# Eight cores, one Mamba block and eight experts: z of chunk 0 moved into the front, B of six scans spread by TensorE, ScalarE's block for chunk 1 made two, the orders laid out anew

## The edit

- z of chunk 0 is computed right after the first projection, and ScalarE takes its silu straight from PSUM between the two silus of the convolution; the load of its weights now goes ahead of the broadcast of the convolution's taps.
- B of scans 4 and 5 of chunk 0, and of scans 0 and 1 of chunk 1, is spread by TensorE and copied by ScalarE too; with the first four scans that is six of chunk 0 and two of chunk 1. Their DMAs through DRAM fall away.
- ScalarE's work for chunk 1 amid the exponentials of chunk 0 was one block after scan 8 (silu, softplus); now silu stands after scan 7 and softplus after scan 11, with a table load more. The split of expert 2's weights moves, and those of experts 3 and 4 go among the exponentials of chunk 1.
- VectorE copies B and C to SBUF first and splits them from there. GpSimd adds the bias of the FFN ahead of the taps.
- TensorE's order in chunk 0 and the four tables are new. In `DVE_AT` scans 0 to 7 and reads 0 to 7 and the first addition of four states now stand ahead of the experts (before: scans 0 to 6, reads 0 to 5).

The core of the diff (the tables of TensorE and ScalarE, which are also new, and small changes of waits are left out):

```diff
@@ -34,31 +34,31 @@
...
-DVE_AT = {"scan 0": -10.5, "scan 1": -9.5, "scan 2": -7.5, "scan 3": -6.5, "read 0": -5.75, "read 1": -4.3333,
-          "scan 4": -4.1667, "read 2": -3.6667, "scan 5": -3.3333, "read 3": -2.5, "read 4": -0.75,
-          "scan 6": -0.5, "read 5": -0.25, "read 6": 0.2, "scan 7": 0.4, "read 7": 0.6, "scan 8": 0.8,
-          "read 8": 1.5, "scan 9": 2.25, "read 9": 2.5, "add_quad 0": 2.75, "scan 10": 3.5, "read 10": 4.3333,
-          "scan 11": 4.6667, "scan 12": 5.25, "read 11": 5.5, "scan 13": 5.75, "read 12": 6.5, "scan 14": 7.25,
-          "read 13": 7.5, "read 14": 7.75, "add_quad 1": 8.1667, "scan 15": 8.3333, "read 15": 8.5,
-          "add_quad 2": 8.6667, "add_quad 3": 8.8333, "gate": 9.5, "norm2": 10.5, "norm2_end": 11.5,
-          "norm3": 13.5, "norm3_end": 14.3333, "split_x": 14.6667, "norm4": 25.5, "norm4_end": 30.5}
...
+DVE_AT = {"scan 0": -10.5, "scan 1": -9.5, "read 0": -8.5, "scan 2": -7.6667, "read 1": -7.3333, "scan 3": -6.75,
+          "read 2": -6.5, "read 3": -6.25, "scan 4": -5.25, "scan 5": -4.25, "read 4": -3.6667,
+          "add_quad 0": -3.3333, "scan 6": -2.6667, "read 5": -2.3333, "scan 7": -1.5, "read 6": -0.6667,
+          "read 7": -0.3333, "scan 8": 0.5, "scan 9": 1.25, "read 8": 1.5, "read 9": 1.75, "scan 10": 2.5,
+          "scan 11": 3.5, "read 10": 4.25, "read 11": 4.5, "scan 12": 4.75, "scan 13": 5.3333, "read 12": 5.6667,
+          "read 13": 6.3333, "scan 14": 6.6667, "read 14": 7.5, "add_quad 1": 8.1667, "scan 15": 8.3333,
+          "read 15": 8.5, "add_quad 2": 8.6667, "add_quad 3": 8.8333, "gate": 9.5, "norm2": 10.5,
+          "norm2_end": 11.5, "norm3": 13.3333, "norm3_end": 13.6667, "split_x": 14.5, "norm4": 29.5,
+          "norm4_end": 30.5}
...
-POOL_AT = {"rsqrt 1 0": 3.5, "split_lo 3": 5.5, "rsqrt 2 0": 7.5, "split_lo 4": 8.5, "second 0": 9.5,
-           "first 0": 11.3333, "first 1": 11.6667, "first 2": 13.5, "second 1": 14.2, "split_lo 5": 14.4,
-           "second 2": 14.6, "first 3": 14.8, "split_lo 6": 15.0714, "split_down 0": 15.1429,
-           "split_down 1": 15.2143, "residuals": 15.2857, "rsqrt 1 1": 15.3571, "split_down 2": 15.4286,
-           "split_lo 7": 15.5, "split_down 3": 15.5714, "split_down 4": 15.6429, "split_down 5": 15.7143,
-           "split_down 6": 15.7857, "rsqrt 2 1": 15.8571, "split_down 7": 15.9286}
...
+POOL_AT = {"split_lo 2": 1.5, "split_lo 3": 2.5, "rsqrt 1 0": 4.5, "first 0": 6.5, "second 0": 7.5,
+           "rsqrt 2 0": 8.5, "first 1": 10.3333, "split_lo 4": 10.6667, "second 1": 12.5, "split_lo 5": 13.3333,
+           "first 2": 13.6667, "second 2": 14.5, "first 3": 15.0667, "split_lo 6": 15.1333, "split_down 0": 15.2,
+           "residuals": 15.2667, "rsqrt 1 1": 15.3333, "split_down 1": 15.4, "split_lo 7": 15.4667,
+           "split_down 2": 15.5333, "rsqrt 2 1": 15.6, "split_down 3": 15.6667, "split_down 4": 15.7333,
+           "split_down 5": 15.8, "split_down 6": 15.8667, "split_down 7": 15.9333}
...
 
             return (e - SPLITS.start // 2) % NE
 
+        def loads_of(q):
+
+            return len([k for k in range(B_SPREAD, q + 1) if k != NQ and k % B_RING == q % B_RING])
+
         def since(eng, s, value):
 
...
@@ -294,12 +298,12 @@
             sp.dma_start(win_sb[:, 0:DI], win[:, 0:DI]).then_inc(win_loaded, DMA)
             load_x(1)
             sp.dma_start(xproj_sb[:, :, :], xproj.rearrange("(t p) n -> p t n", p=P)).then_inc(xproj_loaded, DMA)
+            sp.dma_start(win_sb[:, DI:2 * DI], win[:, DI:2 * DI]).then_inc(winz_loaded, DMA)
             sp.dma_start(taps.rearrange("p k d -> p (k d)"), conv_rows.to_broadcast([P, TAPS * DI])).then_inc(taps_loaded, DMA)
-            sp.dma_start(win_sb[:, DI:2 * DI], win[:, DI:2 * DI]).then_inc(winz_loaded, DMA)
             for e in range(STAGE_RING):
                 load_expert(e)
             store_bc(0)
-            for q in range(2, B_RING):
+            for q in range(B_SPREAD, B_RING):
                 load_b(0, q)
             sp.dma_start(wout_sb[:, :, :], wout.rearrange("(t p) n -> p t n", p=P)).then_inc(tailw_loaded, DMA)
             sp.dma_start(w1_sb[:, :], w1).then_inc(tailw_loaded, DMA)
...
 
                 pe.wait_ge(xnT_ready, c + 1)
                 pe.wait_ge(winz_loaded, DMA)
-                if c == 0:
-                    pe.wait_ge(b_copied, 2)
-                else:
-                    pe.wait_ge(bc_ready, NCH)
-                    pe.wait_ge(bc_rows[1], 1)
+                if c:
+                    pe.wait_ge(b_copied, B_SPREAD + 1)
                 for t in range(NT):
-                    last = mm(ps_m[:, tile(t)], win_sb[:, DI + t * P:DI + (t + 1) * P],
+                    last = mm((ps_b, ps_m)[c][:, tile(t)], win_sb[:, DI + t * P:DI + (t + 1) * P],
                               xnT[:, c, TAPS - 1:], start=True, stop=True)
                 last.then_inc(z_done, 1)
...
-            def spread_b(q):
-
-                pe.wait_ge(bc_ready, 1)
-                if q == 1:
-                    pe.wait_ge(bc_rows[0], 1)
-                spread((ps_b, ps_m)[q], 0, 2 * q, b_spread)
+            def spread_b(c, q):
+
+                pe.wait_ge(bc_ready, c + 1)
+                if c:
+                    pe.wait_ge(dt_ready, NT * NCH)
+                elif q == 0:
+                    pe.wait_ge(sz_ready, 1)
+                elif q == 1:
+                    pe.wait_ge(dt_ready, NT)
+                spread((ps_b, ps_y, ps_m)[q] if c == 0 else ps_m, c, 2 * q, b_spread)
...
             wake(5, ps_y)
             for t in range(NT):
                 x_in(t)
+            z(0)
+            wake(4, ps_y)
             dt_first(0)
             x_proj(0, 0)
             dt_first(1)
             x_proj(0, 1)
             turn1(1)
-            spread_b(0)
+            spread_b(0, 0)
             spread_c(0, 0)
-            spread_b(1)
+            spread_b(0, 1)
+            spread_b(0, 2)
             spread_c(0, 1)
-            z(0)
+            conv()
             for q in range(NQ):
-                sum_y(q)
                 if q + 2 < NQ:
                     spread_c(0, q + 2)
+                sum_y(q)
+                if q == -1:
+                    conv()
                 if q == 0:
-                    conv()
-                if q == 1:
-                    dt_second()
-                if q == 2:
                     for k in range(NT):
                         x_proj(1, k)
+                if q == 2:
+                    dt_second()
+                if q == 4:
+                    spread_b(1, 0)
                 if q == 5:
                     z(1)
 
             out_proj(0, ps_g[0])
             spread_c(1, 0)
             spread_c(1, 1)
-            pe.wait_ge(z_copied, NCH)
+            pe.wait_ge(z_copied, 1)
...
@@ -668,19 +678,20 @@
                 act.wait_ge(xi_done, NT)
                 fn(sg[:, 0, tile(1)], ps_u[1][:, 0:L], ACT.Copy, scale=col("conv_w", 2 * TAPS - 1)).then_inc(tap_made, 1)
 
-            def copy_z(c):
-                act.wait_ge(z_done, c + 1)
-                fn(sz[:, c, :], ps_m[:, :], ACT.Copy).then_inc(z_copied, 1)
+            def copy_z():
+                act.wait_ge(z_done, NCH)
+                fn(sz[:, 1, :], ps_m[:, :], ACT.Copy).then_inc(z_copied, 1)
 
             def silu_z(c):
-                act.wait_ge(z_copied, c + 1)
-                fn(sz[:, c, :], sz[:, c, :], ACT.Silu).then_inc(sz_ready, 1)
+                if c:
+                    act.wait_ge(z_copied, 1)
+                else:
+                    act.wait_ge(z_done, 1)
+                fn(sz[:, c, :], sz[:, c, :] if c else ps_b[:, :], ACT.Silu).then_inc(sz_ready, 1)
 
             def softplus(c):
...
@@ -706,14 +717,16 @@
                     last = fn(dst, dt[:, c, t * L + 1:(t + 1) * L], ACT.Exp, scale=a_neg[:, t, n:n + 1])
                 last.then_inc(dA_ready, 1)
 
-            def copy_b(q):
-
-                if q == 0:
+            def copy_b(c, q):
+
+                if c == 0 and q == 0:
                     act.wait_ge(w_first, 1)
                     fn(b_rep[:, 0, L:2 * L], ps_b[:, L:2 * L], ACT.Copy).then_inc(b_copied, 1)
                 else:
-                    act.wait_ge(b_spread, 2)
-                    fn(b_rep[:, 1, :], ps_m[:, :], ACT.Copy).then_inc(b_copied, 1)
+                    act.wait_ge(b_spread, c * B_SPREAD + q + 1)
+                    if c:
+                        act.wait_ge(w_ready, 2 * (NQ - B_RING) + 1)
+                    fn(b_rep[:, q, :], (ps_m if c else (ps_b, ps_y, ps_m)[q])[:, :], ACT.Copy).then_inc(b_copied, 1)
 
             def high_bc():
 
...
@@ -789,34 +802,39 @@
             evac1(0)
             first_tap()
             take_wdt()
-            for t in range(NT):
-                diag(t)
-            for t in range(NT):
-                silu_x(0, t)
+            diag(0)
+            silu_x(0, 0)
+            silu_z(0)
+            silu_x(0, 1)
             softplus(0)
             for n in range(NS):
                 exps(0, n)
```

(101 more changed lines are left out.)

## What the kernel has to compute

```python
xz = layernorm(x) @ in_proj_w.T;  xi, z = split(xz)          # 256 channels each
xc = silu(causal_conv4(xi) + conv_b)
dt_r, B, C = split(xc @ x_proj_w.T, [8, 24])                 # 16 states
dt = softplus(dt_r @ dt_proj_w.T + dt_proj_b)
h[t] = exp(dt[t] * A) * h[t-1] + dt[t] * B[t] * xc[t]        # for each of 16 states
y = (sum_n h[t, n] * C[t, n] + D * xc) * silu(z)
x1 = x + y @ out_proj_w.T
x2 = x1 + relu(layernorm2(x1) @ ffn_w1.T + ffn_b1) @ ffn_w2.T + ffn_b2
x = layernorm(x + x2)
for e in range(8):
    acc += (silu(x @ Wg[e]) * (x @ Wu[e])) @ Wd[e]           # 128 -> 512 -> 128
out = layernorm(x + acc)
```

## Where the time went without the edit

| | us |
|---|---|
| median of 3 runs (172.07 to 173.99) | 173.07 |
| the profiled execution, its own time | 170.97 |
| its span, first to last instruction of the slowest core | 169.2 |
| busy in it: TensorE matmul, VectorE, GpSimd, ScalarE | 139.2, 125.7, 105.7, 87.1 |
| first scan of chunk 0 starts | 17.95 |
| gate of chunk 0 starts | 55.41 |
| first expert matmul starts | 73.83 |

### One profiled run, no edit

One profiled execution on the slowest core, in us unless ns is written; L12 is line 12 of the kernel. 1 busy time (PEld: TensorE's weight loads), 2 busy tenths in 40 slices (PEclk: granted clock), 3 DMA queues, 4 the chain that ended last, 5 costly groups with the idle time before them and its releaser, 6 DMA issues.

```text
span 169.2 us, 2620 instructions; the slowest of 8 cores (164.5 to 169.2 us)
## 1 busy us (share of the span) xinstructions
PE 139.2 (82%) x861; PEld 114.1 (67%) x861; DVE 125.7 (74%) x210; ACT 87.1 (51%) x165; POOL 105.7 (62%) x83
## 2 busy tenths in 40 slices
PE   7748699599584788399799598899979999999980
PEld 5536465464332667289697496587869999999980
DVE  2396893969996999999999997873167655676642
ACT  4367993989489992012321111807733665555520
POOL 1554629999977999999999994694970030010001
PEclk9978999789999999959999999999999999999998
DMA  5894295369439991074000000000000000000011
GB/s 111 142 252 165 50 196 171 92 146 256 136 51 215 271 200 70 16 180 120 0 6 0 0 0 0 0 4 0 0 0 4 2 0 0 4 0 2 4 31 31
DMA packets 11693, 12.37 MB, mean 73 GB/s; under 512 B 1240, under 2 KB 7576, under 8 KB 11680
## 3 DMA queue, kind: packets, MB, share of 16 engines
q1 hardware_dynamic: 11376, 12.09, 29.2%
q10 hardware_dynamic: 304, 0.11, 0.4%
HBM read 11.87 MB, written 0.33 MB: 72 GB/s over the span
## 4 chain that ended last, share of the span: by engine, by line
POOL 42%; issue 16%; PE 13%; DVE 2%; ACT 1%; POOLq 1%; DVEq 0%; ACTq 0%
POOL state L1158 20%; POOL w_lo L1183 8%; POOL state L1165 6%; POOL wd_lo L1190 5%; PE ps_m L533 1%; POOL rstd L1134 1%; PE ps_g L509 1%; PE ps_g L505 1%; PE ps_u L509 1%; PE ps_u L506 1%; PE ps_g L506 1%; PE ps_u L505 1%; PE ps_m L535 1%; PE ps_m L534 1%; DVE state L927 1%
## 5 line engine op out<-in xcount | busy, mean ns | idle before, releaser
L1158 POOL TENSOR_TENSOR state<-u,b_rep 128x512 f32<-128x512 f32 x31 | 48.7, 1591 | 6.8 <-DMA b_rep<-bc_dram 5.4
L764 ACT ACTIVATE sg<-ps_g 128x512 f32<-128x512 f32 x32 | 19.1, 597 | 46.5 <-PE ps_g L509 45.2
L1024 DVE TENSOR_TENSOR hm<-sg,ps_u 128x512 f32<-128x512 f32 x32 | 21.8, 680 | 16.4 <-PE ps_u L509 11.3
L927 DVE TENSOR_TENSOR_SCAN state<-dA,state 128x512 f32<-128x512 f32 x16 | 26.9, 1680 | 2.7 <-POOL state L1158 2.7
L1134 POOL TENSOR_TENSOR rstd<-ve,minus_half 128x2 f32<-128x2 f32 x8 | 5.6, 696 | 30.8 <-DVE ve L856 30.3
L505 PE MATMUL ps_g<-x_hi,w_lo 128*128 128x256 f32 x64 | 20.6, 322 | 3.4 <-DVE hm L1024 3.0
L1183 POOL TENSOR_TENSOR w_lo<-w_stage,w_hi 128x1024 fp32r<-128x1024 f32 x8 | 21.1, 2636 | 3.5 <-ACT w_hi L752 3.5
L1190 POOL TENSOR_TENSOR wd_lo<-w_down,wd_hi 128x512 fp32r<-128x512 f32 x8 | 10.7, 1358 | 13.8 <-ACT wd_hi L758 13.8
L451 PE MATMUL ps_y<-state,ident 128*128 128x512 f32 x32 | 15.8, 612 | 3.5 <-DVE state L935 3.5
L509 PE MATMUL ps_g<-x_lo,w_hi 128*128 128x256 f32 x64 | 18.1, 283 | 0.0
L506 PE MATMUL ps_g<-x_hi,w_hi 128*128 128x256 f32 x64 | 18.0, 282 | 0.0
(11 more groups left out here) (170 smaller groups left out, 341.7 us busy)
## 6 DMA issues: line engine op xcount, KB each, us to landing
b_rep<-bc_dram SPq DMA_DIRECT2D x14, 256.0 KB, 6.1
w_stage<-wg SPq DMA_DIRECT2D x8, 256.0 KB, 5.8
w_stage<-wu SPq DMA_DIRECT2D x8, 256.0 KB, 6.3
w_down<-wd SPq DMA_DIRECT2D x8, 256.0 KB, 8.0
state<-conv_rows SPq DMA_DIRECT2D x1, 512.0 KB, 7.7
w_sb<-w SPq DMA_DIRECT2D x2, 256.0 KB, 7.0
xf<-x SPq DMA_DIRECT2D x2, 128.0 KB, 3.7
win_sb<-win SPq DMA_DIRECT2D x2, 128.0 KB, 6.5
```

What stands on the lines that cost most here:

```text
L764: fn(sg[:, p % 2, :], ps_g[p % 2][:, :], ACT.Silu).then_inc(silu_ready, 1)
L927: nc.vector.tensor_tensor_scan(state[:, n, :], decay, state[:, n, :], 0.0, ALU.mult, ALU.add).then_inc(scanned, 1)
L1024: tt(hm[:, p % 2, :], sg[:, p % 2, :], ps_u[p % 2][:, :], ALU.mult).then_inc(hm_ready, 1)
L1158: tt(both(state[:, n, :]), both(u[:, c, :]), twice(b_rep[:, q % B_RING, tile(n % 2)]), ALU.mult).then_inc(w_ready, 1)
```

## Forecast, written ahead of the run

The prediction took chunk 0's scans as bound by VectorE, idle there only for its feeders. 1 us at the experts' start plus 3 beside them, minus 0.3 in front, is 3.7 off 173.07: 169.4 us, range 166.8 to 172.2.

## Measured

The edit saved 3.0% of the run time.

The changed kernel takes 166.61 us (median of 4 runs, 166.47 to 166.78), the kernel before 173.31 us beside it (4 runs, 172.07 to 173.99). The ratio is 0.9699, with a 95% interval from 0.9638 to 0.976: faster by 3%.

What follows compares the result with a forecast made beforehand.

Steps and rivals of the forecast that it cites:

- the trade: VectorE work, about 5.5 us, moves from beside the experts to between chunk 0's gate and the first expert matmul.
- two large terms: Experts starting only about 1 us earlier, and 3 us won beside the experts and in smaller gaps behind.
- The gate 5 us earlier: Chunk 0's gate, at 55.41 us, comes some 5 us earlier, with VectorE's waits for GpSimd and ScalarE nearly gone.
- The front: Ahead of the scans: z and one more copy give back about 0.3 us.
- Experts 1 us earlier: First expert matmul, at 73.83 us, only about 1 us earlier, as about 5.5 us of VectorE work moves ahead of it.
- 3 us won beside the experts: Beside the experts VectorE was full and TensorE 3.0 us idle; with smaller gaps behind, 3 us won.
- The way to the other side: GpSimd late at the third norm's rsqrt holds experts 4 us or more, near 175 us; slower by over 1%: 0.07.

## Afterwards

### Why the time came out lower than predicted

The forecast was 169.4 us, 3.7 us or 2.1% off the 173.07 us of the kernel before. The measured time is 166.61 us, 0.2 us under the forecast's range of 166.8 to 172.2 us; it is a gain of 3.0% by the ratio, and of 6.7 us by the medians. The direction and the trade were right. Of the two large terms one came out with the wrong sign and the other was too small; within the two profiles these errors cancelled, which was luck. And the prediction took VectorE alone for the engine that sets when the experts start, where, with the new tables, GpSimd's start decides.

**The main cause.** What feeds GpSimd and VectorE in chunk 0 no longer stops them, and GpSimd comes to its products of chunk 1 earlier. On the slowest core of each profile the first of them started at 51.91 us before and at 43.30 us after. Counted from GpSimd's first product of chunk 0 that is 33.51 and 24.49 us, 9.0 us less. The rows of GpSimd's timeline before account for it: 3.33 us of waiting for B of scans 4 and 5, 2.07 us for B of chunk 1's first pair, and two instructions that moved, 1.41 us for the bias and 2.38 us for a weight split that now stands behind the pair; 9.2 us in all. The two, in the kernel before:

```profile
26.74 1.41 POOL L1172 TENSOR_TENSOR xb<-xf,b_rows 128x256 f32<-128x256 f32 x2
...
47.47 2.38 POOL L1183 TENSOR_TENSOR w_lo<-w_stage,w_hi 128x1024 fp32r<-128x1024 f32 x1
```

What the runs showed of the parts: with B of those four scans by DMA again the changed kernel took 171.3 us, 4.7 us more, and with ScalarE's two blocks made one again, and a later copy of B with it, 169.51 us, 2.9 us more. The two overlap, since together they would exceed the gain. With the new feeding (B of these scans by TensorE, ScalarE's work in two blocks, and the rest of the change but the tables of orders) and the old tables the kernel took 168.33 us, with the old feeding and the new tables 174.29 us. The move of z and VectorE's earlier copy of B and C were not run alone.

**How the start reaches the end.** In the kernel before, VectorE's first scan of chunk 1 stands ahead of the gate and needs that product; on seven of its eight cores the gate started 3.50 us behind the product, on the slowest after this wait:

```profile
53.29 2.20 DVE L927 TENSOR_TENSOR_SCAN state<-dA,state 128x512 f32<-128x512 f32 x1 [1.44 <-POOL state L1158]
```

With the old tables the experts then start a fixed time behind the gate: 17.6 to 18.0 us on seven of eight cores with the new feeding. With the new tables the rsqrt of the second norm stands behind five products of GpSimd and two weight splits, and VectorE waits for it: 1.0 to 2.3 us by core in the changed kernel, 4.6 us on every core with B of the four scans by DMA again. The experts started 29.5 to 31.5 us behind the first of these products on every core of all seven kernels with those tables, wherever the gate was. With B of chunk 1's first pair alone by DMA the product came 2.7 us later, the gate did not move later, and the end still came 2.2 us later. By these waits a still earlier product could gain about 1 us more on the slowest core, until VectorE no longer waits; no run tried it. In the profile's page, the shares of the chain of work that ended last named GpSimd already before; after the change TensorE leads:

```profile
POOL 42%; issue 16%; PE 13%; DVE 2%; ACT 1%; POOLq 1%; DVEq 0%; ACTq 0%
...
PE 52%; POOL 13%; DVE 11%; issue 11%; DMA 6%; ACT 3%; POOLq 1%; SPq 0%; DVEq 0%
```

**The gate 5 us earlier: right.** It went from 55.41 to 50.37 us on the slowest cores (3.7 us in the mean of the cores), and VectorE's waits for GpSimd's products and for ScalarE's exponential, 4.3 and 1.6 us, fell to none and 1.0 us. The front was to give back 0.3 us: the first scan came 0.4 us later on the slowest cores and 0.7 us earlier in the mean.

**Experts 1 us earlier, since 5.5 us of VectorE's work moves ahead of them: the wrong sign.** The first expert matmul came 1.0 us later on the slowest core and 2.4 us later in the mean. The terms did not give 1 us earlier to begin with: 5 us gained at the gate less 5.5 us of work is 0.5 us later. The work was sized nearly right. From gate to expert it took 18.4 us before and 24.5 us after on the slowest cores, and VectorE was busy 5.0 us longer in it; the other 1 us is idle time, half of it the longer wait for the rsqrt of the second norm (1.1 instead of 0.6 us). The stretch from gate to expert, before and after:

```profile
55.41:73.83 18.42, 13.69 (x100) 11.17 (x101) 17.68 (x35) 9.03 (x20) 18.21 (x11) 0.96 0.60 136
...
50.37:74.83 24.46, 17.27 (x108) 14.29 (x106) 22.71 (x39) 12.08 (x27) 22.42 (x14) 0.80 0.44 119
```

So this stretch isn't VectorE's alone, as I had it: it shares the path with GpSimd, and in the mean of the cores, where the gate gained only 3.7 us, the start fell further back.

**3 us won beside the experts: the term that was mis-sized.** It was 5.2 us on the slowest cores (95.4 to 90.2 us from first expert matmul to end) and 5.9 us in the mean (96.0 to 90.1). I had counted the 3.0 us of TensorE's idle time between 80 and 100 us, of which 2.3 went (16.96 to 19.28 us busy of 20), and had put the smaller gaps of chunk 0's other experts into the same 3 us. There TensorE went from 18.20 to 19.12 us busy between 100 and 120 and from 18.84 to 19.99 between 120 and 140, 2.1 us more. The windows of these two stretches before and after the change:

```profile
100.00:120.00 20.00, 18.20 (x108) 14.29 (x106) 12.59 (x24) 9.18 (x17) 13.99 (x10) 1.00 0.00 1
120.00:140.00 20.00, 18.84 (x147) 17.89 (x148) 11.43 (x23) 10.06 (x20) 7.29 (x7) 1.00 0.01 1
...
100.00:120.00 20.00, 19.12 (x121) 16.18 (x120) 12.10 (x27) 8.95 (x16) 10.27 (x7) 1.00 0.00 1
120.00:140.00 20.00, 19.99 (x165) 19.46 (x164) 12.12 (x22) 11.73 (x23) 4.94 (x4) 1.00 0.01 1
```

So the tables trade: in the mean 6 us more ahead of the experts against 5.9 us less beside them. Put on the old feeding they left a loss or nothing (ratio 1.0116, 0.9987 to 1.0245).

**What the sum left out: the slowest of eight.** Within the two profiles the span fell by 4.2 us on the slowest cores and 3.5 us in the mean, near the 3.7 forecast, by the two errors that cancelled. But the profiled execution before took 170.97 us, 2.1 us under the median of 173.07 that I subtracted from. In 14 counted executions of the kernel before the slowest core lay 2.6 us above the mean of the cores (170.7 and 168.1 us); in the four of the changed kernel 1.4 us (164.9 and 163.5). Counted from each core's own first scan, the first product of chunk 1 started 29.2 to 34.0 us later by core before, and 24.91 to 24.96 us later after. With B of the four scans by DMA again it was 26.8 to 30.7 us, and the slowest core lay 2.9 us above the mean. A mean of spans misses this; the slowest core pays it in full.

**The way to the other side.** It said that GpSimd, with more ahead of the rsqrt of the third norm, would be late and hold the experts by 4 us, near 175 us. With the new tables on the old feeding the time was near that, 174.29 us, but by another norm: VectorE waited 4.6 us for the rsqrt of the second norm on seven of eight cores, and on none for that of the third. In the changed kernel GpSimd's earlier start took most of it back; on the slowest core the rsqrt of the second norm was late by 1.1 us, and at the third GpSimd waited 2.0 us for VectorE.

### What to carry to other kernels

Ask of each engine when it can start the next phase, not only when the phase's visible step (here the gate) is done: a feeder with hardly any idle time in the later stretch passes its start on to the end (here over a range of 6.4 us, to within 0.5 us), and a wait of it far ahead of that stretch then counts as much as one in it. Look for that engine in the chain that ended last, before a sum is made from the one that looks busiest. A table of orders and the feeding under it have to be judged together, for the same tables were worth nothing or a loss on the old feeding. Where a tile comes by DMA to eight cores, look at the spread of its consumer's start over the cores (here 4.8 us with the DMAs and 0.05 us without them), for the time is that of the slowest.

### What the runs showed of the hardware

VectorE's scan of a 128x512 tile took 1.21 us in chunk 0, with its decays in PSUM, and 1.66 us on average in chunk 1, with them in SBUF; GpSimd's product took 1.27 us beside the first and 1.58 us beside the second. Lines of VectorE and of GpSimd in the changed kernel, grouped by shape, from 16 to 49 us and from 50 to 102 us (VectorE), and from 16 to 43 us and from 43 to 102 us (GpSimd):

```profile
L947 DVE TENSOR_TENSOR_SCAN state<-ps_u,state 128x512 f32<-128x512 f32 x8 | 9.7, 1212 | 1.0 <-ACT ps_u L717 1.0
...
L947 DVE TENSOR_TENSOR_SCAN state<-dA,state 128x512 f32<-128x512 f32 x16 | 26.5, 1656 | 0.0
```

```profile
L1180 POOL TENSOR_TENSOR state<-u,b_rep 128x512 f32<-128x512 f32 x15 | 18.6, 1266 | 1.3 <-ACT b_rep L724 1.3
...
L1180 POOL TENSOR_TENSOR state<-u,b_rep 128x512 f32<-128x512 f32 x16 | 25.1, 1580 | 0.1
```

The Trainium skill (SBUF — State Buffer, section "SBUF: two separate sides") says that VectorE with two SBUF inputs and GpSimd take turns on one pair of ports, an instruction at a time. By that rule, which these rows agree with, VectorE's and GpSimd's work add up in chunk 1, so that it would help little to move scans from one place beside GpSimd to another; no run here tests this by itself. A pair of rows of the changed kernel shows that decays in SBUF do not by themselves make a scan slower: this scan reads them from SBUF and took 1.21 us, and GpSimd's addition, which started beside it, took 2.20 us, where one of the kernel before (the last row) took 1.29 us:

```profile
59.93 1.21 DVE L947 TENSOR_TENSOR_SCAN state<-dA,state 128x512 f32<-128x512 f32 x1
60.01 2.20 POOL L1187 TENSOR_TENSOR state<-state 128x512 f32<-128x512 f32 x1
...
76.75 1.29 POOL L1165 TENSOR_TENSOR state<-state 128x512 f32<-128x512 f32 x1
```

TensorE ran more at the lower of its clock levels. In the first 150 us it was granted 1.2 instead of 2.4 GHz for 17.5 us per core in the changed kernel and for 8.5 us before (means of the profiles); with the old tables put back it was 11 us. Ahead of these falls TensorE had waited 2.3 us at 57.64 and 1.9 us at 70.66 us for VectorE, in the longer stretch ahead of the experts. Two merged rows of the FFN's first matmul at either level, after and before:

```profile
61.78 1.06 PE L489 MATMUL ps_u<-hT,w_sb 128*128 128x256 f32 x2
```

```profile
62.86 0.59 PE L484 MATMUL ps_u<-hT,w_sb 128*128 128x256 f32 x2
```

Core 3 of the changed kernel's profile had 10.2 us at the lower level and ended 118.6 us behind its first product of chunk 1; core 0, with 20.5 us, took 121.7 us. Between the first product of chunk 1 and the first expert matmul three cores of the changed kernel had 3.4 to 6.8 us at the lower level and needed 29.6 to 29.9 us; the five with 8.9 to 10.0 us needed 30.5 to 31.5 us, and the four at 31.5 us are those on which GpSimd waited 2.0 us for VectorE at the third norm. That the clock made these differences was not tested by itself.
